# Centred attention columns, Square passes for the second variance, and expert weights in longer runs, in a cross-attention and mixture-of-experts layer

### What is the reference?

```python
x = x + xattn(layernorm(x), ctx, Wq, bq, Wk, bk)   # x (4, 256, 256), ctx (4, 256, 128)
x = x + ffn(layernorm(x), gate, wi, wo)            # 8 experts, 256 -> 1024 -> 256, all float32
# xattn: q = ctx @ Wq.T + bq; k = ctx @ Wk.T + bk; a = softmax(q @ k.T); returns ln @ a.T
# ffn: logits = ln @ gate.T; top1 = argmax(logits); rank = place among the tokens of its expert
#      tokens of rank < 160 go to slot (top1, rank); out = softmax(logits)[top1] * gelu(slots @ wi[e]) @ wo[e]
```

### What was edited?

The inputs arrive already laid out: ctx, the weights and the gate turned and packed into one array (`head`), x both ways (`x`, `xT`), and the experts' weights with one run of 8 KB for each partition. So the transposes `ct`, `weightsT`, `gt` and `tl` go, with their copies, and the `ln` pass too. `xm` multiplies raw x by attended columns that have their mean taken off as ScalarE copies them out (`at`), for which VectorE first copies that mean (`column_mean_of`); the first deviation is applied afterwards by `x1`. Each row of x1 then has no mean, and its mean stands in a column of its own, to be added later (on GpSimd L392, on VectorE L814). GpSimd prepares mean minus x (`shifted_input`). The second variance is a Square pass on ScalarE with a running sum (`squared`); its power stays on GpSimd for the first batch, and for the others is a logarithm and an exponential on ScalarE (`guess`) with one corrective step of three small operations on VectorE. The dispatch multiplies the rows as they are, and the deviation stands in the one-hot rows (`pick`), so `tokens` goes. `rk` adds up all batches' ranks in one bank. The third expert's weights (e = 2) go out in six transfers in runs of 2 KB, and no longer wait for x1; from the fourth on they follow the output of x1. The last stack is done in two halves of 128 columns, each with its own output transfer of 512-byte rows.

```diff
+            def weights_in_parts(e):
+                for i in range(PARTS // 2):
+                    some = slice(2 * i * F // PARTS, 2 * (i + 1) * F // PARTS)
+                    sp.dma_start(wi_sb[:, e, :, some], wi_v[e][:, :, some]).then_inc(wi_here[e], 16)
+                for i in range(PARTS):
+                    some = slice(i * IC // PARTS, (i + 1) * IC // PARTS)
+                    sp.dma_start(wo_sb[:, e, some, :], wo_v[e][:, some, :]).then_inc(wo_here[e], 16)
...
+            head(0)
+            head(1)
+            inputs(0)
+            inputs(1)
+            head(2)
+            turned_inputs(0)
+            inputs(2)
+            turned_inputs(1)
...
+            weights_in_parts(2)
...
+            def shifted_input(n):
+                pool.wait_ge(st1_done, n // 4 + 1)
+                nc.gpsimd.tensor_scalar(x_sb[:, n, :], x_sb[:, n, :], -1.0, mv[:, n, 0:1], ALU.mult,
+                                        ALU.add).then_inc(xs_done, 1)
...
+            def at(b, c):
                 if b >= 2:
                     act.wait_ge(xm_done, 2 * (b - 1))
-                copy(lnT[:, b % 2, :, :], p_tl[:]).then_inc(tl_sb, 1)
-            def at(b):
-                if b >= 2:
-                    act.wait_ge(xm_done, 2 * (b - 1))
-                for c in range(HC):
-                    act.wait_ge(at_done, HC * b + c + 1)
-                    copy(attended[:, b % 2, c, E:WIDE], p_at[c][:, E:WIDE]).then_inc(at_sb, 1)
+                act.wait_ge(at_done, HC * b + c + 1)
+                act.wait_ge(column_means, HC * b + c + 1)
+                nc.scalar.activation(attended[:, b % 2, c, G:WIDE], p_at[c][:, G:WIDE], ACT.Identity,
+                                     bias=column_mean[:, b, c:c + 1]).then_inc(at_sb, 1)
...
+            def guess(b):
+                pair = slice(2 * b, 2 * b + 2)
+                act.wait_ge(square_sums, 2 * b + 2)
+                nc.scalar.activation(near[:, pair], rows[:, pair, RSTD], ACT.Ln).then_inc(log_done, 1)
+                act.wait_ge(log_done, b + 1 - BY_LOG)
+                nc.scalar.activation(near[:, pair], near[:, pair], ACT.Exp, scale=-0.5).then_inc(near_done, 1)
+            def squared(n):
+                act.wait_ge(x1_done, n + 1)
+                if n == 0:
+                    act.wait_ge(eps_put, 1)
+                if n >= 2:
+                    act.wait_ge(square_sums, n - 1)
+                nc.scalar.activation(squares[:, n % 2, :], rows[:, n, 0:H + 1], ACT.Square, scale=H ** -0.5,
+                                     accum_out=rows[:, n, RSTD:RSTD + 1]).then_inc(square_sums, 1)
...
+                nc.vector.tensor_copy(column_mean[:, b, c:c + 1], p_at[c][:, HALF + E:HALF + G]).then_inc(column_means, 1)
...
+            def x1(n):
+                dve.wait_ge(rstd1_done, n // 4 + 1)
                 dve.wait_ge(xm_done, n + 1)
-                dve.wait_ge(shift_done, 2 * (n // 2) + 2)
-                nc.vector.tensor_scalar(logits[:, n // 2, n % 2, :], p_xm[n % 2][:, 0:E], std1[:, n:n + 1], None,
-                                        ALU.mult).then_inc(scaled_logits, 1)
-            def part2(n):
-                dve.wait_ge(scaled_logits, n + 1)
-                nc.vector.tensor_tensor(logits[:, n // 2, n % 2, :], logits[:, n // 2, n % 2, :],
-                                        p_xm[n % 2][:, HALF:HALF + E], ALU.add).then_inc(logits_done, 1)
-            def x1(n):
-                dve.wait_ge(xm_done, n + 1)
-                nc.vector.tensor_tensor(halves(rows[:, n, 0:H]), halves(p_xm[n % 2][:, 0:WIDE])[:, :, E:HALF],
-                                        halves(x_sb[:, n, :]), ALU.add).then_inc(x1_done, 1)
-            def bn2(n):
-                dve.wait_ge(x1_done, n + 1)
-                nc.vector.bn_stats(stats[:, 1, n, :], rows[:, n, 0:H]).then_inc(bn2_done, 1)
-            def st2(b):
-                dve.wait_ge(bn2_done, 2 * b + 2)
-                for n in range(2 * b, 2 * b + 2):
-                    last = nc.vector.bn_aggr(rows[:, n, MEAN:RSTD + 1], stats[:, 1, n, :])
-                last.then_inc(stat2_done, 1)
-            def wide(v):
-                return v[:, :, None].to_broadcast([P, 2, E])
-            def veps2(b):
-                pair = slice(2 * b, 2 * b + 2)
-                dve.wait_ge(stat2_done, b + 1)
-                nc.vector.tensor_scalar(rows[:, pair, RSTD], rows[:, pair, RSTD], EPS, None,
-                                        ALU.add).then_inc(veps2_done, 1)
+                dve.wait_ge(xs_done, n + 1)
+                nc.vector.scalar_tensor_tensor(halves(rows[:, n, 0:H]), halves(p_xm[n // 2 % 2][:, n % 2, 0:WIDE])[:, :, G:HALF],
+                                               rstd1[:, n:n + 1], halves(x_sb[:, n, :]), ALU.mult,
+                                               ALU.subtract).then_inc(x1_done, 1)
...
+                nc.vector.tensor_scalar(onehot[:, n, :], first_slots[:], p_rank[:, n * E:n * E + 1],
+                                        rows[:, n, RSTD:RSTD + 1], ALU.is_equal, ALU.mult).then_inc(onehot_done, 1)
...
+            def guess_squared(b):
+                dve.wait_ge(near_done, b + 1 - BY_LOG)
+                nc.vector.scalar_tensor_tensor(mend[:, pair_of(b)], near[:, pair_of(b)], -0.5, near[:, pair_of(b)],
+                                               ALU.mult, ALU.mult).then_inc(square_done, 1)
+            def guess_error(b):
+                dve.wait_ge(square_done, b + 1 - BY_LOG)
+                nc.vector.scalar_tensor_tensor(mend[:, pair_of(b)], rows[:, pair_of(b), RSTD], 0.0, mend[:, pair_of(b)],
+                                               ALU.add, ALU.mult).then_inc(mend_done, 1)
+            def mended(b):
+                dve.wait_ge(mend_done, b + 1 - BY_LOG)
+                nc.vector.scalar_tensor_tensor(rows[:, pair_of(b), RSTD], mend[:, pair_of(b)], 1.5, near[:, pair_of(b)],
+                                               ALU.add, ALU.mult).then_inc(rstd2_done, 1)
...
+            def mm2_last_stack(r, n):
+                bank_free(n)
+                for c in range(2):
+                    o = p_o[n % 2][:, 0:H // 2] if c == 0 else p_end
+                    for i in range(IC):
+                        for j in range(PER_STACK):
+                            e = r * PER_STACK + j
+                            last = mm(o[j * REM:(j + 1) * REM, :], gelu_rows[e][:, i, P:CAP],
+                                      wo_sb[:, e, i, c * P:(c + 1) * P], i, i == IC - 1)
+                    last.then_inc(o_done, 1)
```

More of the change, by code:

```diff
@@ L312, in _ @@
             scatter(1)
-            second_rstd(3)
             scatter(2)
             scatter(3)
-            pool.wait_ge(x1_out, 16 * B)
-            for n, t in enumerate(OUT_TILES):
+            scatter(4)
+            scatter(5)
+            scatter(6)
+            scatter(7)
+            pool.wait_ge(scattered, 16 * NT)
+            pool.wait_ge(disp_done, 2)
+            for n in range(NT):
+                nc.gpsimd.tensor_scalar(rows[:, n, 0:H], rows[:, n, 0:H], 1.0, rows[:, n, MEAN:MEAN + 1], ALU.mult,
+                                        ALU.add).then_inc(full_rows, 1)
@@ new lines, in gate_mean, with en @@
+            def gate_mean():
+                pe.wait_ge(head_here[1], 16)
+                pe.wait_ge(mean_w_done, 1)
+                mm(p_gm, mean_w[:], small[:, W_G:W_G + HC * E], 0, True).then_inc(gm_done, 1)
+            def en(b):
+                pe.wait_ge(q_sb, CHUNK_OF[b] + 1)
+                pe.wait_ge(k_sb, CHUNK_OF[b] + 1)
+                for m in range(2):
+                    last = mm(p_en[b][:, m * S:(m + 1) * S], qT[:, b, m * P:(m + 1) * P], kT[:, b, :], 0, True)
+                last.then_inc(en_done, 1)
@@ new lines, in xm, with rank_base @@
+                if b >= 2:
+                    pe.wait_ge(logits_done, b - 1)
+                    pe.wait_ge(x1_done, n - 3)
+                for c in range(HC):
+                    last = mm(p_xm[b % 2][:, t, 0:WIDE], xT[:, b, c, t * P:(t + 1) * P], attended[:, b % 2, c, :], c,
+                              c == HC - 1)
+                last.then_inc(xm_done, 1)
+            def rank_base():
+                pe.wait_ge(exp_done, 6)
+                pe.wait_ge(rank_consts, 4)
+                nc.tensor.matmul(p_rank, one_row[:], expert_row[:], start=True, stop=False, skip_group_check=True)
@@ new lines, in rk @@
+            def rk(b):
+                pe.wait_ge(mask_done, b + 1)
+                if b:
+                    pe.wait_ge(onehot_done, 2 * b)
+                    pe.wait_ge(numbered, b)
+                last = nc.tensor.matmul(p_rank[:, 2 * b * E:2 * (b + 1) * E], before[:], mask[:, b, :, :], start=False,
+                                        stop=False, skip_group_check=True)
+                for t in range(2):
+                    n = 2 * b + t
+                    if n < NT - 1:
+                        last = nc.tensor.matmul(p_rank[:, (n + 1) * E:], eights[:],
```

(14 more changed lines are left out.)

1040 lines of the change are left out of this document (511 added, 529 removed).

### Where does the old version spend its time?

The page is one execution under the profiler, slowest core; times in us unless marked ns, Lnnn a source line. Parts: engine busy times, 40 slices in busy tenths (PEclk is TensorE's granted clock), DMA queues, the critical chain, the costliest instruction groups (busy, mean ns, idle before and its releaser), DMA issues.

```text
span 118.8 us, 1965 instructions
## 1 busy us (share of the span) xinstructions
PE 107.8 (91%) x718; PEld 94.9 (80%) x718; DVE 35.5 (30%) x177; ACT 40.4 (34%) x105; POOL 25.5 (21%) x41
## 2 busy tenths in 40 slices
PE   4879999999967899999999999999999999999910
PEld 4638787888857799899989989966999989987600
DVE  0078453779986101344006021012002001010110
ACT  4224799999758113032401302300220311300000
POOL 6004300102887600002003003002301203003330
PEclk9999999999997799999999999999999999999995
DMA  2899999999222238999999977958900100101100
GB/s 65 208 300 347 330 374 387 359 385 354 105 76 90 90 95 155 325 395 398 386 382 295 367 262 259 361 153 350 371 23 0 43 1 0 44 0 45 46 4 5
DMA packets 17186, 24.45 MB, mean 206 GB/s; under 512 B 1164, under 2 KB 14488, under 8 KB 17176
## 3 DMA queue, kind: packets, MB, share of 16 engines
q1 hardware_dynamic: 15864, 22.13, 55.3%
q0 software_dynamic: 864, 2.12, 4.9%
q10 hardware_dynamic: 448, 0.07, 0.3%
HBM read 19.82 MB, written 4.76 MB: 207 GB/s over the span
## 4 chain that ended last, share of the span: by engine, by line
PE 74%; DMA 5%; issue 5%; POOL 4%; DVE 4%; ACT 3%; SPq 2%; POOLq 0%
PE bank L833 65%; DMA shared<-in_ctx 5%; PE bank L830 4%; PE bank L842 3%; POOL slots_dram L287 3%; PE bank L907 2%; POOL out L321 1%; ACT shared L358 1%; POOL rows L278 1%; ACT shared L350 1%; DVE rows L554 1%; ACT turner L379 0%; DVE logits L543 0%; DVE shared L770 0%; DVE y L809 0%
## 5 line engine op out<-in xcount | busy, mean ns | idle before, releaser
L833 PE MATMUL bank<-shared,wi_sb 128*128 128x160 f32 x256 | 36.3, 299 | 0.5 <-DVE shared L770 0.5
L833 PE MATMUL bank<-wo_sb,shared 128*128 128x256 f32 (+1 forms) x256 | 36.1, 380 | 0.0
L833 PEld LDWEIGHTS bank<-shared,wi_sb 128*128 128x128 f32 x256 | 35.1, 190 | 0.8 <-issue 0.6
L833 PEld LDWEIGHTS bank<-wo_sb,shared 128*128 128x128 f32 (+1 forms) x256 | 27.8, 150 | 6.0 <-issue 0.7
L465 ACT ACTIVATE shared<-bank 128x480 f32<-128x480 f32 (+1 forms) x24 | 12.6, 526 | 51.4 <-PE bank L833 51.4
L321 POOL DMA_INDIRECT out<-y,got x10 | 9.8, 977 | 64.6 <-DVE y L809 50.1
L809 DVE SCALAR_TENSOR_TENSOR y<-bank,got 128x256 f32<-128x256 f32 x10 | 4.8, 483 | 51.5 <-PE bank L833 51.5
L833 PE MATMUL bank<-attended,shared 128*128 128x272 f32 x32 | 8.6, 401 | 0.4 <-ACT attended L336 0.3
L287 POOL DMA_INDIRECT slots_dram<-rows,slot x8 | 8.1, 1011 | 2.7 <-issue 2.7
L842 PE MATMUL bank<-shared 128*128 128x160 f32 x32 | 6.6, 370 | 0.6 <-DVE shared L642 0.6
L833 PEld LDWEIGHTS bank<-attended,shared 128*128 128x128 f32 x32 | 5.5, 189 | 1.7 <-ACT attended L336 0.7
(11 more groups left out here) (76 smaller groups left out, 94.3 us busy)
## 6 DMA issues: line engine op xcount, KB each, us to landing
wi_sb<-in_L_ffn_wi SPq DMA_DIRECT2D x8, 1024.0 KB, 8.2
wo_sb<-in_L_ffn_wo SPq DMA_DIRECT2D x8, 1024.0 KB, 10.2
slots_dram<-fill SPq DMA_DIRECT2D x1, 1300.0 KB, 10.9
shared<-in_x SPq DMA_DIRECT2D x4, 256.0 KB, 6.2
out<-rows SPq DMA_DIRECT2D x4, 256.0 KB, 5.8
got<-slots_dram SPq DMA_DIRECT2D x1, 780.0 KB, 6.3
got<-slots_dram SPq DMA_DIRECT2D x4, 130.0 KB, 3.0
shared<-in_ctx SPq DMA_DIRECT2D x2, 256.0 KB, 4.8
```

Source lines behind the costliest of these rows:

```text
L833: return nc.tensor.matmul(dst, lhsT, rhs, start=(k == 0), stop=last)
```

### How fast was the old version?

| | us |
|---|---|
| median of 3 runs | 120.25 (119.21 to 121.11) |
| span of the profiled execution, first to last instruction | 118.8 |
| prologue, up to the first expert product | 41.3 |
| experts, to the last product | 72.0 |
| after the last product | 5.5 |

### What did the forecast say?

TensorE was taken to bound prologue and experts' part: prologue 31.4, experts 72.0, pause 0.2 and end 5.0 gave a 108.6 us span; with 1.45 from span to median, 110 us, range 106.5 to 114.5.

### Did it help?

New time over old: 0.932, so faster.

The changed kernel takes 112.91 us (median of 4 executions, 111.69 to 114.27), the kernel before 119.73 us beside it (119.20 to 121.11): a ratio of 0.932, 95% interval 0.920 to 0.945. The profiled execution has a span of 109.9 us and a time of 111.69.

What follows compares the result with a forecast made beforehand.

Steps and rivals of the forecast that it cites:

- (a): Start of the prologue: the first product waits for the first load, until 3.9 us, between 3.6 and 4.6.
- (b): TensorE's slow start in the prologue: half speed until the full level at 10 us, costing 3.05 us (2.0 to 4.3).
- (c): TensorE's pauses in the prologue, twice the earlier share because the chains have one link more: 0.8 us (0.3 to 2.5).
- (d): Handover from the last dispatch product to the first expert product, the copy shared by two engines: 0.55 us.
- the cover that I named for the last tile's chain: End of the prologue: the last tile's 3.2 us chain from `x1` hidden behind 3.6 us of other tiles' dispatch.
- Why the stall at 32 us goes: End of the prologue: GpSimd's 0.71 us powers stood behind scatters; with three of four moved off, scatters wait alone.
- Rival 1: TensorE's clock falls again after a hole in the prologue: 2 us plus 1.5 for the hole, 113.5 us; chance 0.13.
- half the columns and twice the records are the same 3.67 if columns decide: Last stack in two halves: TensorE takes the same 3.67 us as for the 64 records undivided.
- Rival 2: Records, not columns, pace the last stack: 128 at 57 ns take 7.3 us, kernel 113.7 us; chance 0.05.
- The end: After the last product: 0.5 us off (0.1 to 0.9) the earlier 5.5, through halves and bounds in registers, so 5.0.
- The second expert's last tile: Experts' part: its rows arrive later, so TensorE pauses before turning it between 0 and 0.9 us, taken as 0.2.
- rival 3: GpSimd becomes the bound through its eight `shifted_input` passes, deciding from 0.95 us each (forecast 0.57); chance 0.08.

Runs made afterwards that it cites:

- run 7: Changed kernel with the second reciprocal roots of all pairs of row tiles on GpSimd, as in the kernel before, without the guesses and corrective steps: 111.57 us.
- run 4: Changed kernel with the third expert's last stack undivided, one eviction and one scatter of the whole: 111.16 us, ratio 0.925 to the kernel before.
- run 12: Changed kernel with the eight sums of squares for the second variance on VectorE instead of ScalarE's Square passes: 111.82 us.
- 2: Changed kernel with the third expert's weights issued only behind the loads of the gathered tokens: 114.55 us.
- 3: Changed kernel with the third expert's weights in two whole transfers at the same place, runs of 8 KB instead of 2 KB: 113.04 us.
- run 6: Changed kernel with 16 small unused products on TensorE behind its last one before the hole: 112.81 us.
- 10: Changed kernel with the last rank product's semaphore raised by a small fp32 product put right behind it: 112.78 us, the wait 2.65 us.
- 8: Changed kernel without centring the attended columns, so no column means are copied and variances are not the reference's: 111.36 us.
- 5: Changed kernel with 28 more TensorE products raising a semaphore that nobody waits for: 113.38 us, the wait 2.81 us.
- run 9: Changed kernel with about 100 long-met waits on SyncE behind the weights' loads: 114.05 us, VectorE's wait 2.65 us.
- run 11: Changed kernel with the last stack undivided and 8 unused products on TensorE in the hole: 111.07 us, ratio 0.928 to the kernel before.
- run 1: The changed kernel again, unaltered, as the mark: 113.21 us (111.68 to 114.12).

### Why was the prediction right, and where it was off?

*The bound.* Right: TensorE sets the prologue's pace and is without a recorded pause up to 27 us; the first expert product came at 31.6, forecast 31.4. But the parts were off and cancelled, so that the sum came so near is luck. (a) The first product came at 3.40, forecast 3.9 and not under 3.6. (b) The slow start was the term that was mis-sized most: forecast 3.05 us, between 2.0 and 4.3, with the full level at 10 us. Four records at double time and done by 5.13 cost 0.9; with the 0.4 by which the records from there to 9.1 exceed the time of the earlier trace rows, at most 1.2. TensorE had been busy without a pause from 1.11 us on, with products whose result isn't used; before, it paused for the ctx turn. The other way went the work. Busy time in the six stretches from 3.40 to 31.62 is 25.8 us, among it 0.4 of products that only keep TensorE busy, so that 24.2 to 24.5 are left for what was put at 23.1: products follow one another less closely than in the earlier trace rows, two `xm` in 1.03 us (12.73 to 13.76) instead of 0.92. Pauses and handover, (c) and (d), forecast 0.8 + 0.55, took 2.41, the rest of these stretches. The late count is 1.89 of that. It lies inside (c)'s 0.3 to 2.5, but by luck again: the cover that I named for the last tile's chain held, and the hole has another cause. So "no pause longer than 0.9 us before the second expert", named as a sign of being right, didn't come.

*Where the 9.7 us come from.* No run puts the transposes back, so the split is an estimate from the earlier trace rows and the stretches above: 3.0 for the transposes, some 2.6 for the shorter slow start (3.7 before), 1.5 for the half clock at the end of the prologue, 1.1 for pauses (3.5 before, 2.4 now), 0.8 for the earlier first product; 0.7 stays unexplained. "Why the stall at 32 us goes" isn't borne out as it stands: with the powers back on GpSimd (run 7) TensorE waits 0.6 us for the last pick and the kernel is no slower, so the gain as measured didn't need them moved.

*The clock.* Rival 1 had the mechanism, a hole and then a stretch at the lower level, at a chance of 0.13. It came in five of eight executions, for the most part behind the prologue, and cost some 1.3 us in them (113.02 against 111.68), below the 2 that I gave it, as it was 3.4 us long. This is why the median stands 1.2 us above the profiled execution. Its price in one profile was known from the earlier trace rows; that it can come in one execution and not in the next wasn't thought of.

*The last stack.* The step "half the columns and twice the records are the same 3.67 if columns decide" failed: 4.72 us, 1.05 more. Inside a half the columns do decide, by the records: the first half's 64 start between 100.25 and 101.93, 27 ns apart, half of the 57 of whole width, and near the 28 of the earlier trace rows. Rival 2's 57 ns a record, 7.3 us, fell. What the step put at nothing is that two halves are handed over instead of one. TensorE pauses 0.15 us at the border, VectorE goes on with the first half at 102.92, 0.7 after that half's last record ends (102.21), and the last count comes at 105.02, 0.49 after the last record's end (104.53), where run 4 has 0.04. As these ends are modelled, it isn't shown whether the counts are late or the products slower than recorded; the 1.05 us are shown either way. The prediction also counts 128 products where there are 64, with two records each. The Trainium skill, TensorE: Matmul & The Clock Gate, "Wait — 56ns, not 53.3ns?", gives some 62 ns for each product with hardware decoding off; this trace has six bf16 products in 0.31 us, so that bound isn't seen here.

*The other terms.* The end: 4.88, forecast 5.0. The second expert's last tile, forecast 0.2: TensorE's four transposes from 38.66 take 0.75 us up to the next product (39.41) in place of 0.44, so 0.3; the experts' part without its last stack is 0.35 us longer than before. GpSimd's passes: 0.549, forecast 0.57; rival 3 never arose. ScalarE had room, as forecast. VectorE was called the engine nearest to the bound, and run 12 shows it: at 7.00 of 7.00 VectorE comes to the last pick 3 us later. The runs of 2 KB: nothing, as forecast, though their place in the queue is worth 1.9 us, which the forecast had not priced. Span: 108.6 forecast, 109.9 measured: the last stack 1.05, the prologue 0.2, the rest of the experts' part 0.15 over its forecast, 0.1 off at the end. From the span to the time the forecast added 1.45, the gap between a median and the span of another execution; in one and the same execution it is 1.79 (111.69 and 109.9), 0.3 more. With the 1.2 of the half clock that makes the 2.9 us by which the median stands above the number.

*Open.* Why the count is late. Excluded are the weights' traffic and its runs (2, 3), a TensorE that has run dry (6), the form of the product (10) and a fixed place in the program (8). Adding counts or waits lengthened it by 0.2 us at most (5, 9). It shrinks or goes where VectorE's and ScalarE's steps ahead of it are fewer (7, 8) or stand further apart (12), and SyncE is slowed in the same stretch, though not there alone (9). This would fit something that the engines share, semaphores or the taking of the records, when they are all at their densest. A hint that records are lost there: from 21 to 27 us the trace of the change has 30 records of a semaphore's rise for 55 instructions that raise one, from 14 to 21 us 65 for 67; but in run 7, where VectorE waits for no late count, it is 35 for 48 from 21 to 27 us. So it stays a guess: no run shows the cause, and whether the wait would be there without the profiler's records isn't known.

### What carries over to other kernels?

Two engines that hand each other work in short steps can both stand still with no one busy: look for a wait that the page puts down to nothing it knows, and ask for each thing awaited whether its record had ended. A hole on TensorE costs twice when the clock falls behind it; products without use that fit into the hole kept the clock up here in every execution of run 11, at no cost that shows. Dividing the last step so that its output leaves earlier pays only if handing over the parts costs less than it wins: here 0.3 us won at the end stood against 1.0 in the stack. And a sum that comes out right should be checked term by term: here a slow start 2 us too long hid work and pauses that were too short.

### Not expected of the hardware

The count of a TensorE product can be seen 2.5 us after its record ends, while TensorE goes on (run 6). Waits that are long met, on an engine with nothing else to do, passed at one record in 0.39 us (13 in 5.05) beside one in 0.08 (16 in 1.25) a moment later (run 9). The same program stood at half clock for 3.42 us in one execution (run 1) and not in another (the first profile), after the same hole. With the last stack in two halves the last count came 0.49 us after the last record's end, undivided 0.04 (run 4).
